# Cross-attention over 32 batches: weighted sums of four key tiles together, six probability buffers, and query rows copied batch by batch

**Profiler page.** One profiled execution on the slowest core, in us unless ns is written; L12 is line 12 of the kernel. 1 busy time (PEld: TensorE's weight loads), 2 busy tenths in 40 slices (PEclk: granted clock), 3 DMA queues, 4 the chain that ended last, 5 costly groups with the idle time before them and its releaser, 6 DMA issues. The chain is left out here.

```text
span 2019.2 us, 56692 instructions
## 1 busy us (share of the span) xinstructions
PE 1832.6 (91%) x20836; PEld 1332.3 (66%) x20836; DVE 1487.9 (74%) x3219; ACT 1091.5 (54%) x1437; POOL 637.7 (32%) x577
## 2 busy tenths in 40 slices
PE   5677459999999999999998479999999999999995
PEld 4444237777777777777776357777777777777774
DVE  3478378888888888888884367777777777777764
ACT  2255425555555555555555435555555555555553
POOL 1378334444444444444440121111111111111103
PEclk9799769999999999999999789999999999999998
DMA  2000245555555555555542455555555555555540
GB/s 53 1 1 0 52 111 124 122 122 122 122 122 122 122 122 122 122 122 122 122 93 48 87 121 123 122 122 122 122 122 122 122 122 122 122 122 122 123 93 19
DMA packets 56502, 206.53 MB, mean 102 GB/s; under 512 B 17053, under 2 KB 22973, under 8 KB 56445
## 3 DMA queue, kind: packets, MB, share of 16 engines
q1 hardware_dynamic: 54476, 204.80, 43.0%
q10 hardware_dynamic: 1968, 0.96, 0.2%
HBM read 51.83 MB, written 0.92 MB: 26 GB/s over the span
## 5 line engine op out<-in xcount | busy, mean ns | idle before, releaser
L957 ACT ACTIVATE c_probs<-ps 125x896 f32<-125x896 f32 x768 | 704.3, 917 | 539.7 <-PE ps L1028 539.7
L928 DVE TENSOR_REDUCE c_part_max<-ps 128x1 f32<-128x500 f32 x1344 | 837.1, 673 | 117.9 <-PE ps L1005 117.9
L1028 PE MATMUL ps<-c_q_op,c_k_op 103*125 103x224 f32 x3072 | 533.9, 296 | 14.9 <-DMA c_k_op<-c_k_hi 14.9
L1042 PEld LDWEIGHTS ps<-c_probs,c_v_op 125*32 125x32 f32 x12288 | 320.3, 109 | 316.7 <-issue 241.1
L1042 PE MATMUL ps<-c_probs,c_v_op 125*32 125x168 f32 (+1 forms) x12288 | 453.8, 265 | 4.1 <-ACT c_probs L957 2.4
L1028 PEld LDWEIGHTS ps<-c_q_op,c_k_op 103*125 103x125 f32 x3072 | 394.6, 188 | 65.6 <-issue 15.5
L1005 PE MATMUL ps<-c_k_hi,c_q_blk 128*128 128x500 f32 x1344 | 421.6, 400 | 3.2 <-DVE c_k_lo L919 1.5
L861 POOL TENSOR_TENSOR c_q_op<-q_parts,quad_mask 96x224 fp32r<-96x224 f32 x256 | 135.0, 556 | 844.4 <-PE ps L1028 796.8
L1005 PEld LDWEIGHTS ps<-c_k_hi,c_q_blk 128*128 128x128 f32 x1344 | 211.5, 190 | 40.3 <-DVE c_k_lo L919 25.8
L974 ACT ACTIVATE c_v_op<-ps 125x512 f32<-125x512 f32 x192 | 114.6, 599 | 149.3 <-PE ps L1017 149.3
L1017 PE MATMUL ps<-wv,c_ctxT 128*125 128x128 f32 x1536 | 191.9, 277 | 0.0
(11 more groups left out here) (138 smaller groups left out, 1350.7 us busy)
## 6 DMA issues: line engine op xcount, KB each, us to landing
c_k_op<-c_k_hi SPq DMA_DIRECT2D x512, 187.5 KB, 4.6
c_raw<-in_ctx_dram SPq DMA_DIRECT2D x64, 750.0 KB
c_k_op<-c_k_lo SPq DMA_DIRECT2D x256, 187.5 KB, 4.5
q_parts<-q_hi SPq DMA_DIRECT2D x16, 224.0 KB, 9.2
q_parts<-oT_all SPq DMA_DIRECT2D x8, 224.0 KB, 21.7
x_all<-in_x_dram SPq DMA_DIRECT2D x1, 896.0 KB
out_dram<-p_yb SPq DMA_DIRECT2D x8, 112.0 KB, 1.8
w<-in_L_xattn_ff_w_dram ACTq DMA_DIRECT2D x1, 256.0 KB
```

The source lines that it names most:

```text
L928: nc.vector.tensor_reduce(part_max[:, i // 3, i % 3:i % 3 + 1], ps[:, 4 + i % 3, 0:JB], AX.X, ALU.max).then_inc(m["max_done"], 1)
L957: nc.scalar.activation(probs[k][:, :].rearrange("p (a n) -> p a n", a=2), ps[0:JP, 2 * k:2 * k + 2, 0:2 * GT], ACT.Exp).then_inc(m["exped" ...
L1028: mm = nc.tensor.matmul(ps[0:JP, 2 * (n % 2) + g // 2, GT * (g % 2):GT * (g % 2) + GT], k_op[u][:, g, JP * n:JP * n + JP], q_op[u][:, g, : ...
L1042: mm = nc.tensor.matmul(ps[32 * g:32 * g + 32, 7, c0:c1], v_op[u][:, n, GH * VH * g + v0:GH * VH * g + v0 + 32], probs[n % 2][:, GT * g + ...
```

**Old kernel.**

- time, median of 3 runs: 2019.32 us (2017.73 to 2023.07)
- profiled execution, its span: 2019.2 us
- PE busy: 1832.6 us (91%)
- PEld busy: 1332.3 us (66%)
- DVE busy: 1487.9 us (74%)
- ACT busy: 1091.5 us (54%)
- POOL busy: 637.7 us (32%)
- PE in 330 to 1000 us (layer 0's loop): 669.27 of 670 us, clock 1.00
- PE in 1160 to 1850 us (layer 1's loop): 677.90 of 690 us, clock 0.99
- PE in 1070 to 1160 us (between the layers): 55.23 of 90 us, clock 0.83

**Reference program.**

```python
# layer 0: self-attention on x, a feed-forward part, and
xs  = layernorm(src); k2, v2 = heads(xs @ ed_wkv)          # src: (32, 1500, 128)
q2  = heads(layernorm(result) @ ed_wq)                     # (32, 16 heads, 56, 8)
wei = softmax(einsum('bhtd,bhjd->bhtj', q2, k2) * scale)   # over 1500 keys
result = result + merge(einsum('bhtj,bhjd->bhtd', wei, v2)) @ ed_wproj + ...
# layer 1: the same with other weights, context not normalised, then
out = layernorm(result + merge(attention) @ Wo + bo) * ln_g + ln_b
```

**Change tried.** Weighted sums are no longer made one tile behind the scores. Tiles 0 to 3 are summed in one go after the score of tile 4, tiles 4 to 7 after tile 8, and tiles 8 to 11 at the end, behind the first two value projections; the transpose of the maxima and the last value projection come after that. Six probability buffers replace two. The query parts of one batch are copied inside the loop, two batches ahead, into one of two small buffers; ahead of the loop only batches 0 and 1 are copied.

```diff
+VISIT = 4
+NB = 6
-            "q_parts": sb("q_parts", [96, G, TOK]),
+    q_parts = [sb(f"q_parts{u}", [96, G, T]) for u in range(2)]
-    probs = [sb(f"probs{u}", [JP, HT]) for u in range(2)]
+    probs = [sb(f"probs{u}", [JP, HT]) for u in range(NB)]

-    def copy_queries(sp):
+    def copy_queries(sp, q, u, first):
+        if not first:
+            sp.wait_ge(m["q_op_done"], G * (q - 1))
         for part, src in enumerate((s["q_hi"], s["q_hi"], s["q_lo"])):
             for g in range(G):
-                rows = src[32 * g:32 * g + 32, :]
+                rows = src[32 * g:32 * g + 32, bass.ds(q * T, T)]
...
-    def read_sums(dve, b):
+    def read_sums(dve, b, u):
+        dve.wait_ge(*queries_copied(b, u))
...
-        act.wait_ge(m["summed"], NT * b + n - 1 + CREDIT["summed"])
+        act.wait_ge(m["summed"], NT * b + n + 1 - NB + CREDIT["summed"])
...
 def tensor_step(pe, b, u, prepare):
...
-            if n >= 1:
-                weighted_sum(pe, b, u, n - 1)
-        weighted_sum(pe, b, u, NT - 1)
+            if n >= VISIT and n % VISIT == 0:
+                for past in range(n - VISIT, n):
+                    weighted_sum(pe, b, u, past)
         if prepare:
-            for a in range(3):
+            for a in range(2):
                 pe.wait_ge(m["max_done"], 3 * SM * (b + 2) - 2 + a)
                 project_values(pe, b + 1, a, 4 + a)
-                if a == 0:
-                    turn_maxima(pe, b + 1, b)
+        for past in range(NT - VISIT, NT):
+            weighted_sum(pe, b, u, past)
+        if prepare:
+            turn_maxima(pe, b + 1, b)
+            pe.wait_ge(m["max_done"], 3 * SM * (b + 2))
+            project_values(pe, b + 1, 2, 6)
...
 def sync_step:
             copy_keys(sp, b + 1, 1 - u, False)
+        if load_queries:
+            copy_queries(sp, b + 2, u, False)
...
-            copy_queries(sp)
+            copy_queries(sp, 0, 0, True)
+            copy_queries(sp, 1, 1, True)
```

More of the change, by code:

```diff
@@ L791, in cross_attention @@
     negmax = sb("negmax", [128, SM])
-    probs = [sb(f"probs{u}", [JP, HT]) for u in range(2)]
+    probs = [sb(f"probs{u}", [JP, HT]) for u in range(NB)]
     wk, wv = s[f"wk{layer}"], s[f"wv{layer}"]
     k_bias = s["kv_bias"][:, 0:1] if layer == 0 else s["cols"][:, BK:BK + 1]
-    CREDIT = {"scored": 1, "exped": 2, "summed": 2, "sums_read": 1, "transposed": 2, "v_read": 1,
+    CREDIT = {"scored": 1, "exped": 2, "summed": NB, "sums_read": 1, "transposed": 2, "v_read": 1,
               "copied": 16, "max_scored": 1, "normed": 1, "stats_read": 0}
@@ L800, in cross_attention @@
              "max_done", "negmax_done", "max_turned", "max_rows", "v_projected", "v_read", "scored", "exped", "summed",
-             "sums_read", "key_ones", "value_ones", "gates", "q_copied"]
+             "sums_read", "key_ones", "value_ones", "gates", "q_copied0", "q_copied1"]
     Q_COPIED = 3 * G * 16
@@ L808, in loaded, with queries_copied @@
         return m[f"loaded{u}"], 8 * (q - u) + 16
+    def queries_copied(q, u):
+        return m[f"q_copied{u}"], Q_COPIED // 2 * (q - u) + Q_COPIED
     source_ready = (lambda q, u: (m["normed"], q + 1 + CREDIT["normed"])) if layer == 0 else \
@@ L836, in copy_keys @@
                              src[32 * g:32 * g + 32, :].bitcast(F32)).then_inc(m["copied"], 16)
-    def copy_queries(sp):
+    def copy_queries(sp, q, u, first):
+        if not first:
+            sp.wait_ge(m["q_op_done"], G * (q - 1))
         for part, src in enumerate((s["q_hi"], s["q_hi"], s["q_lo"])):
             for g in range(G):
-                rows = src[32 * g:32 * g + 32, :]
-                sp.dma_start(s["q_parts"][32 * part:32 * part + 32, g, :],
-                             rows if part == 2 else rows.bitcast(F32)).then_inc(m["q_copied"], 16)
+                rows = src[32 * g:32 * g + 32, bass.ds(q * T, T)]
+                sp.dma_start(q_parts[u][32 * part:32 * part + 32, g, :],
+                             rows if part == 2 else rows.bitcast(F32)).then_inc(m[f"q_copied{u}"], 16)
     def block_queries(pool, q, u, first):
@@ L856, in expand_queries @@
             pool.wait_ge(m["scored"], 12 * (q - 1) + CREDIT["scored"])
-        else:
-            pool.wait_ge(m["q_copied"], Q_COPIED)
+        pool.wait_ge(*queries_copied(q, u))
         for g in range(G):
-            parts = s["q_parts"][:, g, bass.ds(q * T, T)]
+            parts = q_parts[u][:, g, :]
             nc.gpsimd.tensor_tensor(q_op[u][0:96, g, :, :], parts.unsqueeze(1).to_broadcast([96, GH, T]),
@@ L954, in exponential @@
         act.wait_ge(m["scored"], NT * b + n + 1 + CREDIT["scored"])
-        act.wait_ge(m["summed"], NT * b + n - 1 + CREDIT["summed"])
+        act.wait_ge(m["summed"], NT * b + n + 1 - NB + CREDIT["summed"])
         k = n % 2
-        nc.scalar.activation(probs[k][:, :].rearrange("p (a n) -> p a n", a=2),
+        nc.scalar.activation(probs[n % NB][:, :].rearrange("p (a n) -> p a n", a=2),
                              ps[0:JP, 2 * k:2 * k + 2, 0:2 * GT], ACT.Exp).then_inc(m["exped"], 1)
@@ L1043, in weighted_sum @@
                                       v_op[u][:, n, GH * VH * g + v0:GH * VH * g + v0 + 32],
-                                      probs[n % 2][:, GT * g + c0:GT * g + c1],
+                                      probs[n % NB][:, GT * g + c0:GT * g + c1],
                                       start=(n == 0 and c0 == 0), stop=(n == NT - 1), skip_group_check=True)
@@ L1107, in vector_step @@
             join_maxima(dve, b + 1, False)
-        read_sums(dve, b)
+        read_sums(dve, b, u)
         if prepare:
@@ L1119, in gpsimd_step, with sync_step @@
             normalise(pool, b + 2, u, False)
-    def sync_step(sp, b, u, prepare, load_next):
+    def sync_step(sp, b, u, prepare, load_next, load_queries):
         if load_next:
@@ L1149, in _ @@
                 for u in range(2):
-                    sync_step(sp, b + u, u, True, True)
+                    sync_step(sp, b + u, u, True, True, True)
             for b in TAIL:
-                sync_step(sp, b, b % 2, b + 1 < B, b + AHEAD < B)
+                sync_step(sp, b, b % 2, b + 1 < B, b + AHEAD < B, b + 2 < B)
         @block.gpsimd
@@ L1187, in _ @@
                 row_statistics(dve, 2, 0, EARLY_TILES)
-            dve.wait_ge(m["q_copied"], Q_COPIED)
             with dve.Fori(0, LOOPED, 2) as b:
```

**Outcome.** New time over old: 1.0483, so slower.

The changed kernel took 2117.15 us (median of 4 runs, 2115.98 to 2120.64), against 2019.02 us before (the median with one more run than above): a ratio of 1.0483, interval 1.0468 to 1.0497. It is slower by 98 us, and outside the range that was forecast. In what follows a visit is the making of one or more tiles' weighted sums in one go.

What follows compares the result with a forecast made beforehand. The prediction took TensorE's order to set the period, with VectorE close behind, and a batch to change by about 0. It summed 2019 - 20 (loop starts) - 3 (last batches) + 4 (not explained) = 2000 us, range 1965 to 2035.

Steps and rivals of the forecast that it cites:

- the last batches: Batches at the end of each loop that prepare no maxima: the change gives 3 us there.
- TensorE sets the period before: Both loops before the change: PE never idle, some 25 us a batch; VectorE close behind, 1.26 of a 1.60 us slot.
- Fewer visits save about 2 us of TensorE a batch: Sums in each batch: eleven visits become three, two seams of 0.13 us each, so eight fewer save about 2 us.
- VectorE takes most of it back: Maxima in each batch: VectorE runs dry some 0.8 us in each long visit; the 21 maxima end only about 0.6 us earlier.
- The chain behind the maxima: End of each batch: transpose waits for last sums and their copy, then 1.08 us rows precede the next score; about 1 us exposed.
- The exposed part: Copy and maxima rows before the next score, with only one value projection to cover them: about 1 us a batch.
- The way to the other side: Four-tile visits take 0.52 us a tile as now: each batch grows about 0.9 us, time about 2050 us; slower 0.24.
- The start of the loops: Query copies ahead of each loop delay the keys: 5 and 8 us back in layer 1, 10 in layer 0, less 3: 20.
- The forecast's last line: Whole kernel: 2019 - 20 - 3 + 4 = 2000 us, range 1965 to 2035; faster 0.64, within 0.3% 0.12, slower 0.24.

**Why the forecast of 2000 us was wrong.**

The forecast was 2000 us, range 1965 to 2035: some 20 us back at the starts of the two loops and 3 in the last batches, and about nothing in a batch, because what fewer visits to the sums save TensorE would be taken back by VectorE's maxima and by a chain at the end of the batch.

**The main cause.** The changed kernel took 2117.15 us against 2019.02, because the last four tiles' sums now stand behind two value projections and ahead of the transpose of the maxima. That puts in one chain work that had run side by side: the visit (the four tiles' sums), VectorE's copy of them out of bank 7, the transpose, the maxima rows, the next batch's first score, with a single value projection beside it. From the end of VectorE's last maximum to that score it takes 4.92 us instead of 2.76. With only the query copies changed the kernel took 1996.84 us, so the visits and their order add 120 us. With only the end of the batch put back in the old order and all else changed it took 2005.58 us: 112 of the 120 us were gone. With the new order of the end and the query copies, but no batching of sums, it took 2070.03 us against 1996.84, 1.18 us a batch, in two gaps of 0.72 us (the transpose waits for VectorE's copy) and 0.48 us (the score waits for the maxima rows). With maxima of half the columns, which take VectorE's pace off the path, the new order still costs 1.42 us a batch: 1966.64 us against 1874.79 with the old one. There TensorE's saving pays for it, since the kernel before took 2018.24 us with the same halved maxima; at VectorE's true pace the saving was taken back before the end of the batch, so the order's cost stood alone.

**TensorE sets the period before: right.** With maxima of half the columns, 0.74 us a pair instead of 1.26, the kernel before took 2018.24 us. VectorE was close behind and not in front.

**Fewer visits save about 2 us of TensorE a batch: right, and on the low side.** A visit of four tiles took 1.67 us from start to start, 1.65 forecast, where four single visits take 4 x 0.52 = 2.08. So one more tile in a visit costs (1.67 - 0.52) / 3 = 0.38 us. A slot with a score, two maxima and a sum is 1.60 us long and one without the sum 0.89 where VectorE doesn't hold it up; 0.71 - 0.38 = 0.33 us is what one visit less saves, 2.6 us for eight of them, where the forecast had 8 x 0.26. The Trainium skill says in "TensorEngine Tiling (Array Packing)", Key Properties, that changing the tiling mode drains the TensorE. The trace of the kernel before agrees as far as it goes: in its weight-load timeline the loads for the sums follow 0.35 us without any load:

```profile
1418.90 0.44 PEld L1042 LDWEIGHTS ps<-c_probs,c_v_op 125*32 125x32 f32 x16 [0.35 <-issue]
```

The sums' first matmul starts at 1418.90 too, so this load is not hidden behind the maxima's scores. The page gives no price; 0.33 us for both changes is this case's. With the end in the old order and half maxima, most of the saving showed: periods of 23.48 and 23.19 us against 25.24 and 25.23, and 1874.79 us, with a wait of 0.75 to 1.0 us a batch for the low part of the keys still in it.

**VectorE takes most of it back: right in kind, too small in size.** The forecast had VectorE run dry for 0.8 us in each of the first two visits; it did for 1.36 us. At the start of the first visit it had 1.28 us of maxima left to do, and the next one could start only 2.64 us after that start. The 21 maxima ended 0.33 us earlier in the batch than before, not 0.6. With the end in the old order and full maxima the visits gain nothing over single sums: 2005.58 against 1996.84 us. There the expected saving went into waits of the maxima's scores for a free bank, 2.2 us a batch in the changed kernel's weight loads, and into a wait for the low part of the keys, 0.75 us in layer 1 and 1.02 in layer 0, that the earlier start of the maxima laid open and the forecast had no term for.

**The chain behind the maxima: this step failed.** This is the stretch from VectorE's last maximum to the next batch's first score. The forecast's sum for a batch had two terms: the maxima end 0.6 us earlier, and "about 1 us" of copy and rows lies exposed. By these terms a batch grows by 0.4 us, which the forecast called about 0, give or take 0.5. The exposed part was sized well, 0.72 + 0.48 = 1.2 us. What the sum left out is the third visit itself, 1.74 us of TensorE, which now comes after VectorE's last maximum. Before, TensorE's work from that maximum to the next score was three projections and the transpose, 2.76 us; now 0.79 us of it is done earlier, and the visit stands in its place: 0.95 us net. So the growth in layer 1 is 1.20 + 0.95 - 0.33 = 1.82 us. Of the 1.8 us by which "about 0" missed, 0.95 is the visit, 0.4 the forecast's own terms not added up, 0.3 the maxima that ended less early and 0.2 the exposed part. The way to the other side that the forecast named, a visit of 4 x 0.52 us, did not come to pass; the third visit was as fast as hoped and stood in the wrong place.

**The start of the loops: right, the last batches not.** From first load to first score layer 0 took 9.75 us less and layer 1 14.55, together 24.3 against 20 forecast. With the batch-by-batch copies alone the kernel took 1996.84 us, 24.5 us less than the runs beside it, and the loop's period stayed at 25.25 us. For the last batches, which prepare no maxima, the forecast had 3 us; from layer 0's last transpose of the maxima to layer 1's first load the changed kernel gained 0.3 us, and from layer 1's last one to the end of the span 1.0. The forecast's last line also adds 4 us that its text does not explain. The page's largest idle entry of the changed kernel, 988.8 us in which POOL waits for a copied query part, is work for a batch that isn't due yet, and costs nothing.

**What to carry to other kernels.**

When work is batched to save changes of an engine's mode, look first at where the last batch of it lands: neither it nor what reads it should stand between the last piece of work of the engine close behind and the next round's first. Write a term for every piece of work that changes its place, and add the terms up: here the one left out was 0.95 us in each of 62 rounds. Read the count of instructions in a group against the source before a duration is split among them; here each of these fp32 matmuls leaves two records, so the row of eight value-projection matmuls is one projection of about 1 us, and not two. And a saving on the engine that sets the pace is worth only the distance to the next engine, here 0.34 us for each pair of maxima.

**What was not expected of the hardware.**

In this kernel a single change from full-width matmuls to 32-column ones and back costs 0.33 us, of a 1.60 us slot, worked out from the slots and visits above. Each further tile in the same visit (eight fp32 matmuls of 168 and 56 columns on four column parts) took only 0.38 us. The first two visits of each batch left VectorE idle for 1.36 us each, with three banks to buffer its maxima. And some 36,000 more packets of 224 bytes in the queues of the loops left the period where it was, at 25.25 us.
